# Five norm chains instead of six at the end of the mixing stage, with the last pair's centring placed beside the chain's links

## The diff under test

`CHAINS` becomes (1, 2, 2, 2, 1): the z norm of the last pair and the norm of the sum of pair 2 share one chain of 16 tiles. Between the eight links of that chain's reciprocal root, VectorE also computes (z - mean) * gamma for the eight tiles of the last pair (`scale_centred`). When the root is there, one operation for each tile multiplies by it and adds x plus beta (`add_scaled`), in place of ScalarE's normalising, GpSimd's product with gamma and VectorE's addition of whole groups. The final normalising of the last pair is shared: ScalarE takes group 6 and VectorE group 7. In ScalarE's list the normalising of pair 2 comes behind the tanh of pair 1 instead of ahead of it, and TensorE scores pair 2 before it turns the last pair.

```diff
--- before.py
+++ after.py
@@ -82,30 +82,46 @@
     ch.link(nc.vector.scalar_tensor_tensor(out=var, in0=t1, scalar=-1.0 / D, in1=t0, op0=ALU.mult, op1=ALU.subtract))
 
 
-def first_root(nc, ch, y, v, t0):
-
-
-    ch.link(nc.vector.tensor_scalar(y.bitcast(I32), v.bitcast(I32), -0.5, float(0x5F3759DF - 0x40000000), ALU.mult, ALU.add))
-    ch.link(nc.vector.tensor_tensor(t0, y, y, ALU.mult))
-    ch.link(nc.vector.tensor_tensor(t0, v, t0, ALU.mult))
-    ch.link(nc.vector.scalar_tensor_tensor(out=y, in0=t0, scalar=3.0, in1=y, op0=ALU.add, op1=ALU.mult))
-
-
-def last_root(nc, ch, y, v, t0, scale=1.0):
+def first_root(nc, ch, y, v, t0, beside=lambda n: None):
+
+
+    ch.mark(nc.vector.tensor_scalar(y.bitcast(I32), v.bitcast(I32), -0.5, float(0x5F3759DF - 0x40000000), ALU.mult, ALU.add))
+    beside(0)
+    ch.wait()
+    ch.mark(nc.vector.tensor_tensor(t0, y, y, ALU.mult))
+    beside(1)
+    ch.wait()
+    ch.mark(nc.vector.tensor_tensor(t0, v, t0, ALU.mult))
+    beside(2)
+    ch.wait()
+    ch.mark(nc.vector.scalar_tensor_tensor(out=y, in0=t0, scalar=3.0, in1=y, op0=ALU.add, op1=ALU.mult))
+    beside(3)
+    ch.wait()
+
+
+def last_root(nc, ch, y, v, t0, scale=1.0, beside=lambda n: None):
 
 
     a, s = 0.5 * 1.000875, 0.375 * 0.5 * 1.000875 * scale
     r = math.sqrt(s)
-    ch.link(nc.vector.scalar_tensor_tensor(out=t0, in0=y, scalar=-a * a * r, in1=y, op0=ALU.mult, op1=ALU.mult))
-    ch.link(nc.vector.tensor_tensor(t0, v, t0, ALU.mult))
-    ch.link(nc.vector.scalar_tensor_tensor(out=t0, in0=t0, scalar=-10.0 / 3.0 * r, in1=t0, op0=ALU.add, op1=ALU.mult))
-    ch.link(nc.vector.scalar_tensor_tensor(out=y, in0=t0, scalar=5.0 * s, in1=y, op0=ALU.add, op1=ALU.mult))
-
-
-def inverse_root(nc, ch, y, v, t0, scale=1.0):
-
-    first_root(nc, ch, y, v, t0)
-    last_root(nc, ch, y, v, t0, scale)
+    ch.mark(nc.vector.scalar_tensor_tensor(out=t0, in0=y, scalar=-a * a * r, in1=y, op0=ALU.mult, op1=ALU.mult))
+    beside(4)
+    ch.wait()
+    ch.mark(nc.vector.tensor_tensor(t0, v, t0, ALU.mult))
+    beside(5)
+    ch.wait()
+    ch.mark(nc.vector.scalar_tensor_tensor(out=t0, in0=t0, scalar=-10.0 / 3.0 * r, in1=t0, op0=ALU.add, op1=ALU.mult))
+    beside(6)
+    ch.wait()
+    ch.mark(nc.vector.scalar_tensor_tensor(out=y, in0=t0, scalar=5.0 * s, in1=y, op0=ALU.add, op1=ALU.mult))
+    beside(7)
+    ch.wait()
+
+
+def inverse_root(nc, ch, y, v, t0, scale=1.0, beside=lambda n: None):
+
+    first_root(nc, ch, y, v, t0, beside)
+    last_root(nc, ch, y, v, t0, scale, beside)
 
 
 def tiles_of(ap):
@@ -702,10 +718,10 @@
         DOWN_BANK, UP_BANK, TURN_BANK, ROUTE_BANK = 0, 2, 6, 2
         GATE_BANK, COLUMN_BANK, SCORE_BANK = 0, 2, 4
         PAIR = 2 * SUB
-        BY_ACT = 6
+        BY_ACT = 7
         CONSTS = 9
         Z_ROWS, X_ROWS = (0, 1, 3, 5), (2, 4, 6, 7)
-        CHAINS = (1, 2, 2, 1, 1, 1)
+        CHAINS = (1, 2, 2, 2, 1)
         STEPS = 14
         BY_DVE = 3
 
@@ -735,6 +751,7 @@
         norm_ready = sem("norm_ready")
         z_normal = sem("z_normal")
         z_scaled = sem("z_scaled")
+        z_centred = sem("z_centred")
         x2_ready = sem("x2_ready")
         x2_measured = sem("x2_measured")
         node_in, gate_in = sem("node_in"), sem("gate_in")
@@ -820,8 +837,7 @@
                 pool.wait_ge(consts_ready, 7)
                 nc.gpsimd.tensor_copy(place[:, :], place_i[:, :]).then_inc(consts_ready, 1)
                 nc.gpsimd.tensor_copy(step[:, :], step_i[:, :]).then_inc(consts_ready, 1)
-                for i in range(2, GROUPS // 2):
-                    scale_outputs(i)
+                scale_outputs(2)
                 pool.wait_ge(ends_ready, 1)
                 nc.gpsimd.partition_all_reduce(ends_all, ends, P, bass.bass_isa.ReduceOp.max).then_inc(ends_ready, 1)
 
@@ -909,6 +925,25 @@
                     dve.wait_ge(z_ready, g + 1)
                     measure(xn, g, Z_ROWS[g // 2]).then_inc(z_measured, 1)
 
+                def scale_centred(s):
+
+                    r = Z_ROWS[3] * PAIR + s
+                    t = 3 * PAIR + s
+                    nc.vector.scalar_tensor_tensor(out=xn[:, t, :], in0=xn[:, t, :], scalar=mean2[:, r:r + 1], in1=gamma[:, :],
+                                                   op0=ALU.subtract, op1=ALU.mult).then_inc(z_centred, 1)
+
+                def add_scaled(g):
+                    dve.wait_ge(z_centred, PAIR)
+                    dve.wait_ge(norm_ready, 4)
+                    dve.wait_ge(beta_added, g + 1)
+                    for s in range(SUB):
+                        t, r = g * SUB + s, Z_ROWS[3] * PAIR + g % 2 * SUB + s
+                        ins = nc.vector.scalar_tensor_tensor(out=x1[:, t, :], in0=xn[:, t, :], scalar=rstd2[:, r:r + 1], in1=x1[:, t, :],
+                                                             op0=ALU.mult, op1=ALU.add)
+                    ins.then_inc(x2_ready, 1)
+                    dve.wait_ge(x2_ready, g + 1)
+                    measure(x1, g, X_ROWS[3]).then_inc(x2_measured, 1)
+
                 def add_rows(i):
                     for g in (2 * i, 2 * i + 1):
                         dve.wait_ge(z_scaled, g + 1)
@@ -917,7 +952,7 @@
                         dve.wait_ge(x2_ready, g + 1)
                         measure(x1, g, X_ROWS[i]).then_inc(x2_measured, 1)
 
-                def scale(n, outputs, sums):
+                def scale(n, outputs, sums, beside=lambda n: None):
                     dve.wait_ge(z_measured, 2 * outputs)
                     if sums:
                         dve.wait_ge(x2_measured, 2 * sums)
@@ -925,7 +960,7 @@
                     m, v, y, s0, s1 = (ap[:, tiles] for ap in (mean2, var2, rstd2, t0, t1))
                     pc = Chain(dve, pair_chain, n, STEPS)
                     row_statistics(nc, pc, stats[:, tiles, :], m, v, s0, s1)
-                    inverse_root(nc, pc, y, v, s0)
+                    inverse_root(nc, pc, y, v, s0, beside=beside)
                     assert pc.n == STEPS
                     nc.vector.scalar_tensor_tensor(out=shift2[:, tiles], in0=m, scalar=-1.0, in1=y, op0=ALU.mult, op1=ALU.mult)\
                         .then_inc(norm_ready, 1)
@@ -946,12 +981,12 @@
                 scale(2, 3, 2)
                 add_outputs(6)
                 add_outputs(7)
-                scale(3, 4, 2)
                 add_rows(2)
-                scale(4, 4, 3)
-                add_rows(3)
-                scale(5, 4, 4)
-                dve.wait_ge(norm_ready, 6)
+                scale(3, 4, 3, beside=scale_centred)
+                add_scaled(6)
+                add_scaled(7)
+                scale(4, 4, 4)
+                dve.wait_ge(norm_ready, 5)
                 for g in range(BY_ACT, GROUPS):
                     for s in range(SUB):
                         t, r = g * SUB + s, X_ROWS[g // 2] * PAIR + g % 2 * SUB + s
@@ -1062,11 +1097,11 @@
                         normalize_again(xn, g, chains, Z_ROWS[i]).then_inc(z_normal, 1)
 
                 def normalize_sums(i, chains):
-                    for g in (2 * i, 2 * i + 1):
+                    for g in range(2 * i, min(2 * i + 2, BY_ACT)):
                         normalize_again(x1, g, chains, X_ROWS[i]).then_inc(xn2_act, 1)
 
                 def keep_turned(i):
-                    for g in (2 * i, 2 * i + 1):
+                    for g in range(2 * i, min(2 * i + 2, BY_ACT)):
                         act.wait_ge(turned2, g + 1)
                         if g >= SLOTS:
 
@@ -1099,13 +1134,14 @@
                 act.wait_ge(node_in, 64)
                 keep_turned(0)
                 normalize_sums(1, 3)
-                normalize_outputs(3, 4)
                 keep_projection(0)
                 keep_turned(1)
-                normalize_sums(2, 5)
                 keep_projection(1)
+                normalize_sums(2, 4)
                 keep_turned(2)
                 keep_projection(2)
+                normalize_sums(3, 5)
+                keep_turned(3)
                 keep_projection(3)
                 act.wait_ge(ones_ready, 1)
                 nc.scalar.activation(idle, a_and_one[:, 1:2], ACT.Exp)
@@ -1206,8 +1242,10 @@
                         ins.then_inc(scored, 1)
 
                 for i in range(GROUPS // 2):
+                    if i == GROUPS // 2 - 1:
+                        score(i - 1)
                     turn_again(i)
-                    if i:
+                    if 0 < i < GROUPS // 2 - 1:
                         score(i - 1)
                     project(i)
                 score(GROUPS // 2 - 1)
```

## The computation

```python
# z = mixed output of two experts + normalised input   (out + x in L0_ffn)
def _layer_norm(x, gamma, beta):
    mu = jnp.mean(x, axis=-1, keepdims=True)
    var = jnp.var(x, axis=-1, keepdims=True)
    return (x - mu) * jax.lax.rsqrt(var + LN_EPS) * gamma + beta
x = x + _layer_norm(z, gamma, beta)                     # end of the mixing stage
h_in = _layernorm(x)                                    # input of L1_gnn
h = jnp.tanh(h_in @ W + b)                              # projection
e = (h @ a)[:, 0]; valid = jnp.sum(h, axis=1) != 0      # scores
# then a masked softmax over e and the gather  att @ (h_in @ W)
```

## Baseline

| | before |
|---|---|
| time, median of 3 | 819.14 us (818.82 to 819.97) |
| profiled execution | 821.12 us, span 819.4 us |
| TensorE (PE) busy | 723.5 us, 88% |
| VectorE (DVE) busy | 561.4 us, 69% |
| ScalarE (ACT) busy | 509.9 us, 62% |
| GpSimd (POOL) busy | 180.5 us, 22% |

### Its profile

The page is one execution under the profiler, slowest core; times in us unless marked ns, Lnnn a source line. Parts: engine busy times, 40 slices in busy tenths (PEclk is TensorE's granted clock), DMA queues, the critical chain, the costliest instruction groups (busy, mean ns, idle before and its releaser), DMA issues. The chain is left out here.

```text
span 819.4 us, 11540 instructions
## 1 busy us (share of the span) xinstructions
PE 723.5 (88%) x3481; PEld 424.3 (52%) x3481; DVE 561.4 (69%) x1620; ACT 509.9 (62%) x774; POOL 180.5 (22%) x216
## 2 busy tenths in 40 slices
PE   2848999999999999999994799759999999879992
PEld 1643444444444444444442699535555656568871
DVE  7775667877787887778787547854666554654546
ACT  1736888888888888888883787841323443424330
POOL 2240000000000000000000434200445456646570
PEclk9977999999999999999997799879999999979997
DMA  5206999999998888878780300031002122134008
GB/s 135 78 0 193 300 287 256 291 244 304 266 263 233 239 246 236 258 220 253 230 252 4 140 1 2 0 108 23 27 31 71 57 70 74 43 81 105 23 27 283
DMA packets 97934, 121.92 MB, mean 149 GB/s; under 512 B 8510, under 2 KB 76355, under 8 KB 97616
## 3 DMA queue, kind: packets, MB, share of 16 engines
q1 hardware_dynamic: 93840, 113.72, 48.4%
q0 software_dynamic: 4032, 7.47, 2.8%
HBM read 87.47 MB, written 34.60 MB: 149 GB/s over the span
## 5 line engine op out<-in xcount | busy, mean ns | idle before, releaser
L565 DVE SCALAR_TENSOR_TENSOR probs<-adj,probs 128x1024 f32<-128x1024 int32 x128 | 156.8, 1225 | 82.9 <-ACT probs L538 74.9
L488 PE MATMUL ps<-x,qT 128*128 128x512 f16 x768 | 189.2, 384 | 3.4 <-PEq L210 3.4
L538 ACT ACTIVATE probs<-ps 128x1024 f32<-128x1024 f32 x128 | 131.1, 1024 | 52.2 <-PE ps L488 52.2
L549 ACT ACTIVATE mask<-probs 128x1024 fp8e4<-128x1024 f32 x128 | 134.0, 1047 | 0.0
L500 PE MATMUL ps<-probs,v 128*128 128x512 f32 x256 | 130.7, 592 | 0.0
L1461 PE MATMUL ps<-mask,parts 128*128 128x512 fp8e4 x512 | 119.7, 385 | 8.4 <-DVE parts L1828 8.4
L488 PEld LDWEIGHTS ps<-x,qT 128*128 128x128 f16 x768 | 75.8, 99 | 95.8 <-issue 7.4
L571 DVE TENSOR_TENSOR p_lo<-probs,p_hi 128x512 f16<-128x512 f32 x128 | 87.6, 685 | 0.1
L785 POOL MEMSET hT<- 128x128 f32 x1 | 0.2, 204 | 379.1 <-POOLq L441 379.1
L1461 PEld LDWEIGHTS ps<-mask,parts 128*128 128x128 f16 x512 | 50.2, 100 | 61.4 <-DVE parts L1828 8.5
L1788 POOL DMA_INDIRECT mixed_spill<-mask x70 | 68.9, 985 | 53.9 <-issue 28.2
(11 more groups left out here) (308 smaller groups left out, 1011.7 us busy)
## 6 DMA issues: line engine op xcount, KB each, us to landing
adj<-in_adj SPq DMA_DIRECT2D x128, 512.0 KB, 4.6
sorted_rows_spill<-blank SPq DMA_DIRECT2D x32, 528.0 KB, 7.0
sorted_rows_spill<-blank SPq DMA_DIRECT2D x14, 330.0 KB, 8.4
mask<-sorted_rows_spill SPq DMA_DIRECT2D x35, 132.0 KB, 2.3
mask<-mixed_spill SPq DMA_DIRECT2D x7, 512.0 KB, 7.7
mask<-in_x SPq DMA_DIRECT2D x4, 512.0 KB, 6.4
feat_spill<-mask SPq DMA_DIRECT2D x8, 256.0 KB, 2.0
x_feat<-in_x SPq DMA_DIRECT2D x8, 256.0 KB, 4.4
```

Source lines behind the costliest of these rows:

```text
L488: ins = nc.tensor.matmul(out, qT[:, q_half, j], kT[:, c, k_half * GROUP:(k_half + 1) * GROUP], start=(n == 0), stop=(n == 2))
L538: nc.scalar.activation(probs[:, k % RING, :], ps[:, b:b + 2, :].rearrange("p b n -> p (b n)"), ACT.Exp, scale=1.0 / QK_SCALE ** 2).then_in ...
L549: nc.scalar.activation(mask[:, k * W:(k + 1) * W], probs[:, k % RING, :], ACT.Sign, saturate=False).then_inc(mask_kept, 1)
L565: nc.vector.scalar_tensor_tensor(out=probs[:, k % RING, :], in0=adj[:, k % LOADS, :], scalar=0.0, in1=probs[:, k % RING, :], op0=ALU.is_gt ...
```

## A guess before measuring

Ahead of the gather, one chain over VectorE, ScalarE and TensorE was taken as the bound, with TensorE waiting. About 1.7 us gained at the full clock, less about 1.3 us for the low clock, left 0.4: 818.7 us, range 816.9 to 820.9.

## Measured

Run time went up by 0.54%.

| | before | changed |
|---|---|---|
| time, median of 11 | 819.55 us (818.69 to 821.56) | 824.00 us (822.97 to 829.02) |
| ratio changed to before | | 1.0054, 95% interval 1.0039 to 1.0069 |
| profiled execution | 821.12 us, span 819.4 us | 823.22 us, span 821.5 us |
| VectorE busy | 561.4 us | 558.9 us |
| ScalarE busy | 509.9 us | 508.9 us |

The change made the kernel slower by 0.54%, about 4.4 us. VectorE and ScalarE have less to do and the kernel takes longer. TensorE has the same work ahead of it in both kernels, but in the eight traces of this document it began between 512.39 and 516.87 us, so positions are compared from this point on.

What follows compares the result with a forecast made beforehand.

Steps and rivals of the forecast that it cites:

- the tanh of pair 0: ScalarE ahead of the first scores: with eight normalising activations of 3.19 us taken away, it comes about 3.0 us earlier.
- the second normalising: ScalarE's normalising of pair 2: starts at about 524.3 instead of 525.93, 1.6 us earlier.
- the shared chain: VectorE's chain for pair 2, with eight centring operations added: ready near 523.5 instead of 525.9.
- the last one: VectorE's last chain, ahead of the final normalising: ready near 530.6, 1.0 us earlier.
- The gain of 1.7 us: End of TensorE's last score: at the full clock, about 1.7 us before 540.8.
- The term for the clock: TensorE's low clock falling on scores and projection of pairs 1 and 2: about 1.3 us of gain paid back on average.
- 3.1 us as the worst: Whole low stretch in series: 1.9 us on the scores, 1.2 us more on the projection; time 820.6 us.
- The later normalising of group 6: ScalarE, behind both tanh of pair 2 at about 533: activations cost 1.6 us, save half of VectorE's 2.14; nearly even.

## Afterwards

### Why the prediction was wrong

The prediction was 818.7 us, likeliest unchanged, with a range up to 820.9. The kernel took 824.0 us against 819.55, 0.54% slower.

**The main cause of the outcome** is TensorE's low clock. In the kernel before, 6.8 us of the scoring stage ran at the granted clock 0.50, the 1.2 GHz level; in the changed kernel about 17 us did, right up to the last projection, and the stage grew from 26.8 to 32.0 us. With every idle gap of TensorE in the changed kernel filled by matmuls that serve nothing, the clock stayed at 1.00, the same stage took 26.1 us and the whole kernel 1.0015 (interval 1.0002 to 1.0028) of the one before instead of 1.0054 (1.0039 to 1.0069). How much of the clock is low over a whole execution does not show the loss: both profiled executions had a mean granted clock of 0.951. What counts is which work stands in the low stretch. The blocks show it one by one:

| block of the changed kernel | at 0.50 | at 1.00, gaps filled |
|---|---|---|
| scores of pair 1 | 3.41 us | 1.85 us |
| projection of pair 2 | 3.76 us | 1.96 us |
| scores of pair 2 | 3.41 us | 1.95 us |
| projection of pair 3 | 3.78 us | 1.88 us |

**The path on VectorE and ScalarE was read rightly.** The prediction had the tanh of pair 0 about 3.0 us earlier; counted from the gate product it came at 5.2 us instead of 8.3. It had the second normalising 1.6 us earlier; it came 1.5 us earlier. It had the shared chain ready 2.4 us earlier and the last one 1.0; they were 2.3 and 1.2 us earlier. A link with a centring beside it took 0.35 us where a bare one took about 0.21.

**The gain of 1.7 us was about right, but little of it came from the new order.** The prediction set the new order at the full clock against the kernel before as it ran. The filled kernel's stage is 0.7 us shorter than that of the kernel before, with another 0.7 us in which the fill itself held back the turning of group 6. That gives an estimate of 25.4 us, a gain of 1.4. But the kernel before had its own low stretch in this sum. With twelve matmuls in its longest gap it reached the scores of pair 1 at the full clock 15.7 us after the gate product, and the rest takes 9.95 us at the full clock: an estimate of 25.7 us for the old order. So about 1.1 us of the gain is the low stretch of the kernel before, and about 0.3 us the order. The times of the whole kernels fit this: with all gaps filled, the changed one took 821.62 us and the one before 821.60.

**The term for the clock was mis-sized, and this is the step that failed.** The prediction named the mechanism: the idle time moves later, and a low stretch behind it falls on scores and projections in series. It put 1.3 us of the gain as paid back, and 3.1 us as the worst. Against the stage of about 25.4 us that the filled kernel gives without the fill's own 0.7 us, the low clock cost 6.6 us. Two assumptions made it too small. One was that a low stretch keeps the length it had. It grew from 6.8 to 17 us, although TensorE was busy for 16.4 of 16.9 us in it. The other was to price one block of scores and one projection where four blocks and a turning stood in series.

**The later normalising of group 6 did not add to it.** The prediction had group 6 wait on ScalarE for the tanh of pair 2 and called its price nearly even. At 1.2 GHz that tanh waited 4.52 us for its projection, and group 6 was normalised from 534.55 although its scale was ready at 528.8. Yet it was ready at about 536.2, and TensorE was busy with the scores of pair 2 until 537.0. With twelve matmuls in two gaps, and the clock at 1.00 there, TensorE waited 0.44 us for group 6; with the last pair turned ahead of the scores of pair 2 it waited 2.31 us.

**Rivals.** That the new path is longer at any clock is refuted by the filled kernel: 26.1 us, or about 25.4 without the fill's own cost, against 26.8 for the kernel before as it ran and an estimate of 25.7 for its order at the full clock. That the new place of pair 2's scores made it slower is refuted too: with that one piece undone the kernel took 828.5 us, ratio 1.0091. But the order of TensorE's work does bear on the low stretch: with the projection of pair 2 ahead of the scores of pair 1 and 2, the same matmuls had 10.2 us at the low clock, and the kernel took 821.07 us, ratio 1.0023. Its interval, 0.9997 to 1.0050, overlaps that of the changed kernel.

**What stays open.** Each kernel has one profiled execution, and the clock falls at different places from one to the next, so the lengths of the stretches are single readings; the times are medians of ten or eleven, and of four for the kernel at 828.5 us. 1.2 us of the loss did not come back in the filled kernel. The profiled execution of it was a favourable one: its mean granted clock was 0.961, and the ten executions had 0.950 to 0.961. From these means, with two levels of clock, comes an estimate of 72 us of low clock in an execution of the filled kernel and 82 us in one of the changed kernel. So the fill took away about 10 us on average, and not the 17 us of the two traces; where in the other executions the rest lay was not seen. Why the clock falls where it does is not shown by any run.

### What to carry to other kernels

In a stage where TensorE waits in short gaps, a microsecond won on another engine can move the gaps and with them the place where the clock is low; read the granted clock in windows across the stage, and price the low clock on every TensorE block that would stand in series behind the gap, not on the blocks that stand there now. A low stretch of 6.8 us cost about 1.1 us here by estimate where TensorE would else have waited for a normalising, and 2.3 us more where it fell 7 us later, on work with no waiting beside it. Work handed from a free engine to one whose list stands behind TensorE's results inherits TensorE's delays, and what that costs depends on what else TensorE has to do in the meantime: nothing in the changed kernel, 2.31 us with the scores taken out of the wait.

### What the runs showed of the hardware that was not expected

- The clock fell with no long gap ahead of it. In the changed kernel with twelve matmuls added it went to 0.50 at 521.6, and in the 7 us before, from 514 to 521, TensorE had been busy for 5.46 us with no single idle gap over 0.88 us. The Trainium skill says in "TensorE: Matmul & The Clock Gate", Part 1, that "the default state is throttled, and activity releases the throttle"; the two levels that it gives, 1.2 and 2.4 GHz, are the 0.50 and 1.00 of these windows. The trace agrees for an idle engine: in the 8.42 us without work ahead of the gather the clock fell to 0.50 in both kernels.
- The clock also fell with almost no idle time ahead of it. In the kernel before with all gaps filled it fell at 525.7, and TensorE had been busy for 10.66 of the 10.95 us before. In the changed kernel with the projection of pair 2 first it fell at 533.3, behind 3.00 us without any idle time, the last of them in scores with two output columns. So a filled gap is no assurance, and it was one only in the trace of the changed kernel with all gaps filled.
- A busy TensorE did not bring the clock back for long. It stayed at 0.50 for 16.9 us in which the profile shows TensorE busy for 16.42. Scores with two output columns parted the projections there; with turning and projection of pair 2 in one piece the clock was back after 3.4 us, and with nine matmuls of 512 columns behind the projection of pair 1 after 6.8. No run separates the width of the matmuls from their order.
- A low stretch of the same length, 6.8 us, cost the kernel before 2.3 us more when it began 7 us later. Each of the two stages is one trace.
